# Seven quadrant products for the first layer of two blocks, and another order at the end of block 0

### Which function is being tuned?

```python
xn = layernorm(x)                                  # x: (8, 2048, 1024)
q, k, v = split(xn @ in_proj_w.T)                  # 16 heads of 64, q and k with rotary positions
s = softmax(mask(q @ k.T / 8)) @ v                 # causal window of 250 tokens
s = s @ out_proj_w.T
h = concat([xn, -xn])                              # 2048 wide
h = relu(s0 * (h @ sign(k0))) * 2                  # sign(k): +1 where True, -1 where False; 2048 -> 4096
h = relu(s1 * (h @ sign(k1))) * 2                  # 4096 -> 4096
g = silu(s2 * (h @ sign(k2)))                      # 4096 -> 1024
out = x + s * g
```

### What does the change do?

In blocks 2 and 3 the first layer is also computed by seven products on quadrants: tokens in two halves of 256, input features in two halves, output features in two halves. A product is 2 x 4 matmuls of 256 columns for one group g of 512 output features. VectorE makes four token sums at the start of the block, and combines in each round; ScalarE copies the first product and applies the relu to the four quadrants. The four sums of D's quadrants are made once, during the second layer of block 1 (`d_sums` on VectorE, `d_cast` on ScalarE), stored in `w0t`, and loaded beside D: two tiles of 512 KB a round instead of one. The sums of h1's quadrants are made in two bulks. In block 0 the last round has another order, and two of the weight sums of the second layer (`wsum`) are put between and after the rotations.

```diff
+F0_FROM = 2
+F0_ROUNDS = ["q k 1 6 7 2 5 v 4 3".split()] + ["1 6 q 7 2 k 5 4 v 3".split()] * 6 + ["q k 1 6 7 2 5 v 4 3".split()]
+F0_ORDERS = [[int(i) for i in r if i.isdigit()] for r in F0_ROUNDS]
+F0_BANK = {1: 0, 2: 0, 6: 1, 5: 2, 3: 2, 7: 5, 4: 6}
+F0_RAW = {1: (0, 0), 2: (0, 1), 3: (1, 1)}
+F0_T = {5: 0, 7: 1, 6: 2, 4: 3}
 FIRST_F = 8
-ROUNDS = [["f q f k f".split()] * 4 + ["f q f v k f v".split()] * 4] * NB
+ROUNDS = [["f q f k f".split()] * 4 + ["f q f v k f v".split()] * 3 + ["f q v f k v f".split()]]
+ROUNDS += [["f q f k f".split()] * 4 + ["f q f v k f v".split()] * 4] * (NB - 1)
...
+            def f0_product(b, g, m):
+                n = m0_no(b, g)
+                bk = F0_BANK[m]
+                fresh = m not in (2, 3)
+                if fresh:
+                    wait_bank(bk)
+                ring_wait(e, ("d", b, g))
+                ring_wait(e, ("t", b, g))
+                if g == 0 and m == 6:
+                    e.wait_ge(v_xs, 4 * (b - F0_FROM) + 4)
+                if m == 2:
+                    e.wait_ge(a_s10, n + 1)
+                elif m == 3:
+                    e.wait_ge(d_c220, n + 1)
+                dt, tt = [ring_tile((k, b, g))[:].bitcast(F8) for k in "dt"]
+                for fc in range(2):
+                    for kc in range(4):
...
+                        ins = e.matmul(ps[bk][:, fc * 256:fc * 256 + 256], w, a,
+                                       start=fresh and fc == 0 and kc == 0, stop=fc == 1 and kc == 3,
+                                       skip_group_check=True)
...
+            def h1_bulk(b, first, last):
+                cols = slice(first * 512, last * 512 + 512)
+                a11, a21, a22, t2, t3 = [quad(h1, n)[:, cols] for n in ("a11", "a21", "a22", "s2", "s3")]
+                e.wait_ge(a_f0, 32 * b + 4 * last + 4)
+                mark(e.tensor_sub(t3, a11, a21))
+                settle()
+                mark(e.tensor_add(a21, a21, a22))
+                settle()
+                e.tensor_sub(t2, a21, a11).then_inc(v_h1, last - first + 1)
...
+            def token_sums(b):
...
+                e.wait_ge(s_xT, 16 * 4 * b)
+                e.wait_ge(p_w, 70 * b)
+                e.tensor_add(t1, x21, x22).then_inc(v_xs, 1)
+                e.tensor_sub(t3, x11, x21).then_inc(v_xs, 1)
+                e.wait_ge(v_xs, n + 1)
+                e.tensor_sub(t2, t1, x11).then_inc(v_xs, 1)
+                e.wait_ge(v_xs, n + 3)
+                e.tensor_sub(t4, t2, x12).then_inc(v_xs, 1)
...
+                if m == 6:
+                    e.wait_ge(a_s10, n + 1)
...
+                    e.tensor_add(s2[par][:], s1[par][:], bank[:]).then_inc(d_s20, 1)
+                elif m == 7:
+                    e.wait_ge(d_s20, n + 1)
+                    e.tensor_add(s3[par][:], s2[par][:], bank[:]).then_inc(d_s30, 1)
+                elif m == 5:
+                    e.wait_ge(d_s30, n + 1)
+                    e.tensor_sub(s1[par][:], s3[par][:], bank[:]).then_inc(d_c220, 1)
...
+                if b >= F0_FROM:
+                    token_sums(b)
+                    for r in range(8):
+                        for kind in F0_ROUNDS[r]:
+                            if kind in "qk":
+                                rope(b, r, int(kind == "k"))
+                            elif kind in "67543":
+                                f0m_combine(b, r, int(kind))
+                        if r == 5:
+                            h1_bulk(b, 0, 3)
...
                     rope(b, r, 0)
                     if b == 0 and r in (0, 4, 5):
                         conv0({0: 3, 4: 6, 5: 7}[r])
+                    if b == 0 and r == 7:
+                        wsum(0, 3)
                     rope(b, r, 1)
+                    if b == 0 and r == 7:
+                        wsum(0, 5)
...
                     if b == 0 and r >= 5:
-                        for q in {5: (1,), 6: (2,), 7: (5, 3)}[r]:
+                        for q in {5: (1,), 6: (2,), 7: ()}[r]:
                             wsum(0, q)
...
+                    if b >= F0_FROM and t == 1:
+                        h1_bulk(b, 4, 7)
+                    if b >= F0_FROM and t == 6:
+                        h1_s4(b)
+                    if b == 1 and 4 <= t < 44:
+                        dg, part = divmod(t - 4, 5)
+                        if part < 3:
+                            d_sums(dg, part)
```

More of the change, by code:

```diff
@@ L120, in build_nc @@
     first = [at(f"first{i}", [128, 4096], U8, h2, i * 8192 + 4096) for i in range(4)]
+    xs = {m: at(f"xs{m}", [128, 1024], F16, h2, i * 2048) for i, m in enumerate((5, 6, 7, 3))}
     Tb = [at(f"T{i}", [128, 768], F32, att, i * 3072) for i in range(2)]
@@ L159, in build_nc @@
     s_xT = sem("dma_xT")
+    s_dl = [sem(f"dma_D_again{i}") for i in range(2)]
+    s_t0 = [sem(f"dma_D_sums_store{i}") for i in range(2)]
+    p_m0 = sem("pe_f0_product")
+    a_s10 = sem("act_f0_s1")
+    a_t0 = sem("act_D_sums")
+    d_s20 = sem("dve_f0_s2")
+    d_s30 = sem("dve_f0_s3")
+    d_c220 = sem("dve_f0_c22")
+    d_c210 = sem("dve_f0_c21")
+    d_c120 = sem("dve_f0_c12")
+    v_xs = sem("dve_token_sums")
+    v_dy = sem("dve_D_bytes")
+    v_dx = sem("dve_D_sums")
+    v_s4 = sem("dve_h1_S4")
     s_hT = {q: [sem(f"dma_h2T_{q}_{c}") for c in range(2)] for q in ("c11", "c21", "c22", "c12")}
@@ L251, in av_bank, with m0_no, m0_done, d_tiles @@
         return ft_bank(G, 1 if 4 <= u < 10 else 6, 1)
+    def m0_no(b, g):
+        return 8 * (b - F0_FROM) + g
+    def m0_done(b, g, m):
+        return 7 * m0_no(b, g) + F0_ORDERS[g].index(m) + 1
+    def d_tiles(g):
+        return ringP[2 * (g % 2)], ringP[2 * (g % 2) + 1]
     def hT_done(b, G, q, c):
@@ L279, in build_nc @@
     ring_seq = []
+    base_of = {}
     for b in range(1, NB):
+        base_of[b] = len(ring_seq)
         for g in range(8):
             ring_seq.append(("d", b, g))
+            if b >= F0_FROM:
+                ring_seq.append(("t", b, g))
         for G in range(4):
@@ L402, in ring_key_free @@
             return [(p_w, f2_done(0, 1, 3))]
+        if kind in "dt" and key[1] >= F0_FROM:
+            return [(p_m0, m0_done(key[1], key[2], 3))]
         if kind == "d":
@@ L427, in load_seq @@
                     load(key, dw0.ap()[key[2]])
+                elif key[0] == "t":
+                    if key[1] == F0_FROM:
+                        e.wait_ge(s_t0[key[2] % 2], 16 * 4)
+                    load(key, dw0t.ap()[key[2]])
                 elif key[0] == "f1":
@@ L480, in load_q @@
                         e.wait_ge(p_op, 8 * b - (0 if j else 2))
+                elif b == 1:
+                    e.wait_ge(s_t0[t // 2], 16 * 4)
                 elif t == 0:
@@ L492, in load_q, with load_d @@
                 e.dma_start(ringP[t][:].bitcast(BF16), dwb.ap()[wp_row(kind, j)]).then_inc(s_Q[t], 16)
+            def load_d(g):
+                if g < 2:
+                    e.wait_ge(p_qk, 32)
+                    e.wait_ge(p_v, 16)
+                    if g == 0:
+                        for i in range(4):
+                            e.wait_ge(s_dst[i], 16 * 2)
+                else:
+                    e.wait_ge(v_dx, 2 * (g - 1))
+                if g < 2:
+                    for i in (2 * g, 2 * g + 1):
+                        e.wait_ge(s_pst[i], 16 * p_seen[(2, "qk" if i < 2 else "v", i % 2)])
+                e.dma_start(d_tiles(g)[0][:], dw0.ap()[g]).then_inc(s_dl[g % 2], 16)
             def load_tables(b):
@@ L520, in _ @@
             for b in range(NB):
-                base = 78 * (b - 1)
-                if b:
+                base = base_of.get(b, 0)
+                fbase = base + (16 if b >= F0_FROM else 8)
+                if b >= F0_FROM:
+                    for r in range(8):
+                        if r < 6:
+                            load_q(b, "qk", r + 2)
+                        load_seq(base + 8 + 2 * r)
+                        load_seq(base + 9 + 2 * r)
+                        if r == 3:
+                            load_q(b, "v", 2)
+                            load_q(b, "v", 3)
+                    for j in range(4):
+                        load_q(b, "wo", j)
+                elif b:
                     load_seq(base + 8)
@@ L527, in _ @@
                             load_seq(base + 8 + [0, 2, 3, 4, 0, 5, 6, 7][r])
-                        if b >= 2 and r < 6 or 4 <= r < 6:
+                        if 4 <= r < 6:
                             load_q(b, "qk", r + 2)
@@ L532, in _ @@
                             load_q(b, "v", 3)
-                    for j in range(4):
-                        load_q(b, "wo", j)
+                    load_d(0)
+                    load_d(1)
                 for t in range(58 if b else 57):
@@ L540, in _ @@
                             if t % 2 == 0:
-                                load_seq(base + 14 + t)
-                                load_seq(base + 15 + t)
+                                load_seq(fbase + 6 + t)
+                                load_seq(fbase + 7 + t)
```

(172 more changed lines are left out.)

2 lines of the change are left out of this document (added).

### What did one profiled run look like?

One profiled execution on the slowest core, in us unless ns is written; L12 is line 12 of the kernel. 1 busy time (PEld: TensorE's weight loads), 2 busy tenths in 40 slices (PEclk: granted clock), 3 DMA queues, 4 the chain that ended last, 5 costly groups with the idle time before them and its releaser, 6 DMA issues.

```text
span 1515.4 us, 25981 instructions; the slowest of 8 cores (1508.8 to 1515.4 us)
## 1 busy us (share of the span) xinstructions
PE 1482.6 (98%) x8432; PEld 753.3 (50%) x8432; DVE 831.4 (55%) x1926; ACT 539.8 (36%) x1005; POOL 88.8 (6%) x164
## 2 busy tenths in 40 slices
PE   6998999999999999999999999999999999999998
PEld 2446888884444444444444444444444444444443
DVE  4888676765375555444346645544444654445324
ACT  4545656534352343331122333332112233333111
POOL 2111000022110000000100000000010000000000
PEclk9999999999999999999999999999999999999999
DMA  9986888798883889878563388887765248798752
GB/s 303 315 290 164 217 188 209 214 218 262 239 296 98 216 199 225 215 196 215 154 221 98 106 202 203 214 215 200 205 197 156 98 138 193 195 198 195 210 152 83
DMA packets 234978, 299.74 MB, mean 198 GB/s; under 512 B 173536, under 2 KB 173664, under 8 KB 232288
## 3 DMA queue, kind: packets, MB, share of 16 engines
q1 hardware_dynamic: 215936, 220.47, 56.0%
q0 software_dynamic: 18912, 77.61, 16.1%
HBM read 217.29 MB, written 41.94 MB: 171 GB/s over the span
## 4 chain that ended last, share of the span: by engine, by line
PE 94%; DMA 3%; DVE 1%; issue 1%; ACT 1%; SPq 0%; DVEq 0%; ACTq 0%
PE ps L915 38%; PE ps L803 14%; PE ps L1015 12%; PE ps L956 12%; PE ps L825 7%; PE ps L1036 4%; PE ps L838 4%; PE ps L854 2%; PE ps L875 2%; DMA ringA<-k 1%; DMA PT<-P 1%; DMA xb<-x 0%; DMA ringP<-wps 0%; ACT ringP L1100 0%; ACT g L1192 0%
## 5 line engine op out<-in xcount | busy, mean ns | idle before, releaser
L915 PE MATMUL ps<-ringA,h 128*128 128x512 fp8e4 x2688 | 591.1, 380 | 0.4
L915 PEld LDWEIGHTS ps<-ringA,h 128*128 128x128 f16 x2688 | 258.9, 98 | 318.1 <-issue 13.2
L803 PE MATMUL ps<-xn,ringA 128*128 128x512 f16 x1024 | 236.8, 382 | 1.4 <-ACT xn L1085 1.4
L1121 ACT ACTIVATE P<-T,mng 128x384 f16<-128x384 f32 (+2 forms) x256 | 149.3, 584 | 140.2 <-DVE mng L1507 139.6
L1015 PE MATMUL ps<-ringA,h 128*128 128x512 fp8e4 x768 | 171.0, 379 | 0.0
L1107 ACT ACTIVATE h<-ps,small 128x512 f16<-128x512 f32 x128 | 87.8, 688 | 213.9 <-PE ps L803 213.9
L803 PEld LDWEIGHTS ps<-xn,ringA 128*128 128x128 fp8e4 x1024 | 100.8, 98 | 124.3 <-issue 5.2
L1507 DVE CUSTOM_DVE_ANT_0 T<-ps,mask 128x384 f32<-128x384 f32 (+2 forms) x256 | 125.1, 528 | 52.7 <-PE ps L854 52.5
L825 PE MATMUL ps<-xn,ringP 128*128 128x512 f16 x512 | 120.9, 379 | 0.0
L1015 PEld LDWEIGHTS ps<-ringA,h 128*128 128x128 f16 x768 | 75.1, 98 | 90.7
L956 PE MATMUL ps<-h,ringA 128*128 128x256 f16 x992 | 110.7, 273 | 0.0
(11 more groups left out here) (119 smaller groups left out, 1210.8 us busy)
## 6 DMA issues: line engine op xcount, KB each, us to landing
ringA<-k SPq DMA_DIRECT2D x130, 512.0 KB, 5.0
ringA<-w1s SPq DMA_DIRECT2D x96, 512.0 KB, 4.8
stage<-wp POOLq DMA_DIRECT2D x20, 1024.0 KB, 16.2
ringP<-wps SPq DMA_DIRECT2D x40, 512.0 KB, 4.8
ringA<-w0s SPq DMA_DIRECT2D x24, 512.0 KB, 6.6
ringA<-w2s SPq DMA_DIRECT2D x24, 512.0 KB, 4.2
wps<-ringP POOLq DMA_DIRECT2D x16, 512.0 KB, 8.3
w1s<-ringA POOLq DMA_DIRECT2D x16, 512.0 KB, 4.8
```

The lines of the kernel that those rows point to most:

```text
L803: ins = e.matmul(ps[bk][:], w[:, col:col + 128], xn[:, kc * 512:kc * 512 + 512], start=kc == 0, stop=kc == 7)
L915: ins = e.matmul(ps[bk][:], a[:, kc * 256 + c * 128:kc * 256 + c * 128 + 128], w[:, :, kc, :], start=fresh and kc == 0, stop=kc == 15, ski ...
L1121: e.activation(dst, src, AF.Exp, bias=mng[:, col:col + 1], scale=-1.0, accum_out=sums[:, col:col + 1]).then_inc(a_exp, 1)
```

### What were the times without the change?

| | |
|---|---|
| median of 3 runs | 1520.95 us (1514.55 to 1614.82) |
| profiled execution | 1516.94 us, span 1515.4 us |
| PE busy | 1482.6 us (98%) |
| DVE busy | 831.4 us (55%) |
| ACT busy | 539.8 us (36%) |
| DMA | 198 GB/s mean |
| phase A of block 2 (763 to 864 us), PE / DVE / ACT busy | 101.0 / 56.9 / 27.5 us |
| granted TensorE clock | 0.997 to 1.000 on all cores |

### What was predicted before the run?

TensorE, busy 1482.6 of 1515.4 us, was taken to bound the kernel where the change acts. Savings of 12, new waits of 15 and two gains of 1 summed to about +1 us: forecast 1515 us, range 1503 to 1526.

### What happened to the run time?

Run time stayed within half a per cent, up by 0.28%.

The changed kernel takes 1523.57 us in the median of 20 runs, against 1516.72 us for the kernel before in the same session; by the undisturbed runs alone the ratio is 1.0028 (95% interval 1.0016 to 1.0040), about 4.3 us slower. (Both medians hold some runs in which one die, four of the eight cores, ran slowly; the ratio does not.)

The account below looks back on a forecast made before the run.

Parts of the forecast that it names:

- The work added to block 1 lies on engines half idle and should cost nothing: Block 1: the work added there was claimed to cost 0 us, as its engines are half idle.
- 6.0 saved: First layer of blocks 2 and 3: seven products take 49.3 us of TensorE instead of 55.3, saving 6.0 us a block.
- 7.7 of new waits: First layer of blocks 2 and 3: TensorE loses 7.7 us a block waiting for VectorE's sums and combines.
- 0.5 given back: First layer of blocks 2 and 3: the value product no longer comes last, giving back half a microsecond a block.
- the token sums: Start of blocks 2 and 3: four chained VectorE sums end at 774.3, product 6 wants them at 772.0; 2.3 us lost.
- the first product 3: Start of blocks 2 and 3: the first combine stands behind both rotations, so product 3 waits about 1.8 us more.
- 0.17 a round: Rounds 1 to 5, blocks 2 and 3: rotation and combine delay product 3 some 0.3 us each, 1.6 in all.
- the bulk sums: After round 5, blocks 2 and 3: three VectorE sums of 2048 columns, about 4 us, hold up round 6 by 2.
- Block 0's new order: Block 0: the new order should recover about 1 us of the 1.24 us that its first product waited.
- The sum: Whole kernel: -12 + 15 - 1 - 1, about +1 us on the profiled 1515.4 us.

### Why was the prediction wrong?

The main cause of the slower time is what the making of D's quadrant sums put on the DMA queue in block 1. The second layer there took 208.1 us before and 212.2 after, in the mean of the cores of one profiled execution each. Without the making of the sums it took 208.0 on every core, with the sums computed but their 16 transfers left out 210.2, and with the transfers but no computing 214.6. TensorE waits there for the transposed probabilities. Their transfers share SyncE's queue (q1 below) with 4 MB of added loads of D and with 2 MB of output weights that were moved to a late point, and the DMA engines also with 4 MB of added stores, which GpSimd issues (q0). The second cause is at the seams of the first layer in blocks 2 and 3 (its start, its combines, its end), where new waits took more than the seven products saved: 1.4 us lost a block. The new order in block 0 gave part of all this back. The views of transfers in the second layer of block 1, core 0 (bytes and share of the 16 engines; then KB each and median us to landing), before and then after:

```profile
q1 hardware_dynamic: 53947, 41.52, 83.2%
q0 software_dynamic: 752, 2.62, 3.6%
...
PT<-P SPq DMA_TRANSPOSE x16, 6.3
```

```profile
q1 hardware_dynamic: 55280, 46.41, 88.2%
q0 software_dynamic: 1904, 6.82, 9.8%
...
PT<-P SPq DMA_TRANSPOSE x16, 7.4
```

Point by point:

- "The work added to block 1 lies on engines half idle and should cost nothing" is the step that failed. It looked at VectorE and ScalarE, and there it holds: computing the sums without the transfers cost a wait of 0.2 us, beside the late loads'. It did not look at the DMA engines, of which SyncE's queue alone took 83% in that stage; with the other queues the share was 0.87 before and 0.99 after on core 0. Of the 4.1 us, 2.1 (210.2 less 208.1) are there without D's loads and stores: 1.8 of wait for the last transposed probabilities, behind the late loads of output weights, and 0.2 for VectorE. The other 2.0 (212.2 less 210.2) come with D's loads and stores. The two parts do not simply add up: with the late loads put behind the last transpose the wait at the end of the stage, 0.6 to 3.1 us on seven of the eight cores with the whole change, vanished on all, yet the stage took 211.7 us, because earlier waits were longer. No run tells whether these earlier waits come from the order on the queue or from the load on the engines. As for the wait at the end, 3.5 us of lateness were there when SyncE issued the transpose: 180.7 us into the stage before, 184.2 with the late loads ahead of it and none of D's transfers, both on core 0. The Trainium skill, page "DMA: Bandwidth & Descriptors", section "Queues, rings and completion order", says that each DMA engine takes a ring's descriptors in the order of the ring; that the wait went when the loads were put behind the transpose agrees. But the 3.5 us arose before the transpose was issued, and no run shows how much the order on the ring added behind it.
- A block's phase A was said to end 1.2 us later (6.0 saved, 7.7 of new waits, 0.5 given back). It ended 1.4 us later, from 98.3 to 99.7 us. In the timeline after, two product units start 0.87 us apart (777.33 and 778.20, core 0), so 56 of them take 48.8 us against 55.3, a saving of 6.5. The idle times before TensorE were 1.74 us for the token sums (forecast 2.3), 1.16 for the first product 3 (1.8), 0.17 a round (0.3) and 1.34 behind the bulk sums (2). Counted from start to start each costs 0.16 more, so the loss a round was 0.33 us, as forecast, and the others were smaller than forecast. Two of the forecast terms did not follow from their own rows: four sums of 0.69 after 771.2 end at 774.0 and not 774.3, which makes 2.0 us lost, and 2.9 + 0.7 against 3.5 leaves 0.1 us a round and not 0.3. Two waits had not been foreseen: 1.77 us for the two weight conversions behind the last combine, and up to 1.9 us for the value weights in round 4 (0.65 in the mean of both blocks' cores). That the sum came out near is luck: terms too large and terms missing cancelled. That the waits took the gain is shown by their removal: phase A fell to 94.3 us, the whole to 0.9968 of the time before.
- Block 0's new order was to bring about 1 us. Alone it brought 4.4 us in the whole time (0.9971, interval 0.9958 to 0.9983) and 2.9 in block 0's stages of one execution. The term was mis-sized: not only the first product's wait fell (1.24 to 0.30 us), but also that of product 6 for a ScalarE cast, 2.08 us on five of eight cores, vanished.
- The sum was +1 us on the profiled span of 1515.4, and the forecast 1515 us, no change; measured was +4.3 us, a small but certain loss. An unseen cost of 4.1 us in block 1 met an underrated gain in block 0, so that the total lay nearer to the forecast than its parts. Set against block 0's order alone, the rest of the change costs 5.8 us in the mean of the cores of one execution each (the last matmul ends at 1509.2 instead of 1503.4 us). The stages account for it: 4.1 in the second layer of block 1 and 2.7 in the first layers of blocks 2 and 3, less 1 in the rest. By the two ratios (1.0028 over 0.9971) it is 8.6 us. Most of the difference is on record in the other runs: over all runs behind the two ratios the mean of the cores rose from 1507.8 to 1514.3 us, by 6.5, and the slowest core, which sets the time, from 1511.5 to 1519.8, by 8.3. The cores lie further apart in the changed kernel.

### What carries over to other kernels?

Before work is moved into a stage whose compute engines have room, look at the DMA share of that stage and at which transfers the bottleneck engine waits for. Here a burst of loads ahead of a short, urgent transpose on the same queue cost a wait of 0.6 to 3.1 us on seven of eight cores; issued three units later, behind the transpose, it cost none at that place, though the stage as a whole was not shown to gain. When a bottleneck engine gets less work, list what it will then wait for at each seam (start of stage, last combine, next stage's conversions); here 6.5 us saved a block turned into 1.4 us lost. Changes made together should be measured alone: half of this one gained 0.29%, and the other half hid it.

### What did the runs show of the hardware?

Some waits of TensorE were dearer than themselves. On core 4 of the kernel after, and on core 6 of the kernel with the four late loads put behind the last transpose, these stretches follow waits of 2.38 us (ended at 644.27) and 6.01 us (ended at 605.76); behind the counts stand the granted clock, the DMA share and GB/s:

```profile
640.00:644.00 4.00, 1.90 (x11) 0.60 (x9) 2.39 (x7) 1.45 (x2) 0.00 (x0) 1.00 1.25 163
644.00:648.00 4.00, 3.73 (x32) 1.82 (x33) 0.99 (x2) 2.73 (x6) 0.44 (x1) 0.68 1.06 376
648.00:652.00 4.00, 4.00 (x18) 1.72 (x17) 1.45 (x4) 0.67 (x2) 0.09 (x1) 0.89 1.09 289
652.00:656.00 4.00, 4.00 (x20) 1.80 (x19) 3.68 (x14) 1.83 (x6) 0.00 (x0) 1.00 0.99 289
```

```profile
606.00:610.00 4.00, 4.00 (x31) 2.05 (x28) 0.00 (x0) 3.36 (x6) 0.00 (x0) 0.50 1.05 377
610.00:614.00 4.00, 4.00 (x16) 1.68 (x15) 0.93 (x2) 0.14 (x1) 0.00 (x0) 0.80 0.64 149
```

A granted clock of 0.50 is 1.2 GHz, the lower of two levels; the mixed values are stretches with some of both. In the first case the missing clock adds up to 0.32 x 4 + 0.11 x 4 = 1.7 us, in the second to 2.8 us, so a wait for a transfer of 2.38 us cost about 4.1. The Trainium skill, page "TensorE: Matmul & The Clock Gate", section "What's actually happening", names the same two levels and an idle engine as what brings the lower one; these stretches agree. Not each such wait brings it. On core 6 of the kernel after a wait of 2.10 us in block 1 left the granted clock of that stage at 1.00. On core 0 the 1.77 us wait at 868.58 left the second layer of block 2 at its 208.0 us, and on core 5 the same wait was followed by a stretch at 0.57:

```profile
866.00:870.00 4.00, 4.00 (x12) 1.46 (x11) 3.14 (x12) 2.53 (x5) 0.00 (x0) 0.57 0.94 352
```

In blocks 2 and 3 this wait stands ahead of 16 second layers, two on each core; five of them took 209.7 or 209.8 us and the others mostly 208.0. This is part of why cores with the same program and like waits end 7 us apart.
